# Ten row-tile buffers for eight, with the two parameter rows staged in the last two

**Profiler page.** The page is one execution under the profiler, slowest core; times in us unless marked ns, Lnnn a source line. Parts: engine busy times, 40 slices in busy tenths (PEclk is TensorE's granted clock), DMA queues, the critical chain, the costliest instruction groups (busy, mean ns, idle before and its releaser), DMA issues.

```text
span 1256.1 us, 1763 instructions
## 1 busy us (share of the span) xinstructions
PE 27.6 (2%) x32; PEld 10.5 (1%) x32; DVE 1127.0 (90%) x385; ACT 31.9 (3%) x137; POOL 0.2 (0%) x4
## 2 busy tenths in 40 slices
PE   8000000000000000000000000000000000000000
PEld 3000000000000000000000000000000000000000
DVE  1999999999998999899989999899989999899984
ACT  1000000000000000000000000000000000000000
POOL 0000000000000000000000000000000000000000
DMA  9899999999999999999999999999999999999999
GB/s 390 362 434 430 430 434 430 430 433 431 429 434 431 429 434 430 430 433 431 430 433 431 429 434 430 430 434 430 430 433 431 429 434 430 430 434 430 430 432 388
DMA packets 36870, 536.94 MB, mean 427 GB/s; under 512 B 4098, under 2 KB 4098, under 8 KB 4098
## 3 DMA queue, kind: packets, MB, share of 16 engines
q1 hardware_dynamic: 18434, 268.46, 50.1%
q10 hardware_dynamic: 18434, 268.46, 49.9%
HBM read 268.47 MB, written 268.44 MB: 427 GB/s over the span
## 4 chain that ended last, share of the span: by engine, by line
DMA 69%; DVE 19%; issue 8%; PE 2%; DVEq 0%; SPq 0%; ACTq 0%
DMA out_y<-x 50%; DMA x<-in_r_X 19%; DVE products L93 11%; DVE x L98 8%; PE bias_all L77 1%; PE bias_all L84 1%; DVEq L25 0%; DMA alphas_row<-in_L_rec_alphas 0%; SPq L59 0%; ACTq L127 0%; DVEq L92 0%; DVEq L107 0%
## 5 line engine op out<-in xcount | busy, mean ns | idle before, releaser
L93 DVE SCALAR_TENSOR_TENSOR products<-x,alphas_all 128x4096 f32<-128x4096 f32 x128 | 566.0, 4422 | 110.1 <-DMA x<-in_r_X 83.5
L98 DVE SCALAR_TENSOR_TENSOR x<-x,gain,bias_all 128x4096 f32<-128x4096 f32 x128 | 572.8, 4475 | 0.0
L124 ACT ACTIVATE gain<-dot 128x1 f32<-128x1 f32 x128 | 26.0, 203 | 1184.8 <-DVE products L93 1184.8
L77 PE MATMUL bias_all<-alphas_row,ones 1*128 1x512 f32 x16 | 14.0, 1064 | 4.0 <-DMA alphas_row<-in_L_rec_alphas 4.0
L84 PE MATMUL bias_all<-bias_row,ones 1*128 1x512 f32 x16 | 13.9, 1056 | 0.0
L93 DVE DVE_READ_ACCUMULATOR products<-x,alphas_all 128x1 f32 x128 | 10.4, 81 | 0.0
L84 PEld LDWEIGHTS bias_all<-bias_row,ones 1*128 1x128 f32 x16 | 5.3, 332 | 8.3 <-issue 7.8
L77 PEld LDWEIGHTS bias_all<-alphas_row,ones 1*128 1x128 f32 x16 | 5.1, 329 | 11.3 <-issue 11.3
L133 ACT COPY alphas_all<-bias_all 128x512 f32<-128x512 f32 x8 | 4.7, 586 | 11.4 <-PE bias_all L77 11.4
L133 ACT ACT_TABLE_LOAD x1 | 1.3, 1283 | 1.3 <-PEq L159 1.3
L101 DVE MEMSET ones<- 1x128 f32 x1 | 0.2, 165 | 0.8 <-PEq L159 0.8
## 6 DMA issues: line engine op xcount, KB each, us to landing
x<-in_r_X SPq DMA_DIRECT2D x128, 2048.0 KB, 15.7
out_y<-x ACTq DMA_DIRECT2D x128, 2048.0 KB, 43.1
alphas_row<-in_L_rec_alphas SPq DMA_DIRECT2D x1, 16.0 KB
bias_row<-in_L_rec_bias ACTq DMA_DIRECT2D x1, 16.0 KB
```

What stands on the lines that cost most here:

```text
L77: nc.tensor.matmul(bias_all[:, c], ones[:], alphas_row[:, c], start=True, stop=True).then_inc(alphas_spread, 1)
L93: nc.vector.scalar_tensor_tensor(products[:], x[s][:], 1.0, alphas_all[:], ALU.mult, ALU.mult, accum_out=dot[:, s:s + 1]).then_inc(dot_don ...
L98: nc.vector.scalar_tensor_tensor(x[s][:], x[s][:], gain[:, s:s + 1], bias_all[:], ALU.mult, ALU.add).then_inc(scaled, 1)
L124: nc.scalar.activation(gain[:, s:s + 1], dot[:, s:s + 1], ACT.Copy, bias=1.0).then_inc(gain_ready, 1)
```

**Timings so far.**

| what | before |
|---|---|
| median of 3 runs (lowest to highest) | 1258.51 us (1257.43 to 1258.93) |
| profiled execution | span 1256.1 us (the profile gives it no other time) |
| VectorE busy | 1127.0 us, 90% of the span |
| two passes of VectorE over a tile | 4422 and 4475 ns |
| bytes moved, mean rate over the span | 536.94 MB, 427 GB/s |
| load, issue to landing (median) | 15.7 us |
| store, issue to landing (median) | 43.1 us |
| VectorE's idle time before its first pass, waiting on loads | 110.1 us, of which 83.5 us |

**Task.**

```python
xa = X @ alphas
val = X * xa[:, None]
return val + bias + X        # each row: x * (1 + x . alphas) + bias
```

**Modification.** The buffers are ten, and twelve full rounds of ten tiles are followed by a tail of eight tiles. The alphas row lies in partition 0 of the tenth buffer and the bias row in that of the ninth, so their own storage is gone. Both rows are loaded from ACT's queue, alphas first, each as 16 pieces of 256 elements; SP's queue starts with the tiles. SP issues eight tiles at once and the ninth and tenth when the bias has been spread. VectorE's and ScalarE's loops run over full rounds and then over the tail. R is 1, so the inner loops over j run once.

```diff
-    TILES = ROWS // P
-    SLOTS = 8
-    ROUNDS = TILES // SLOTS
+    R = 1
+    BLOCKS = ROWS // (P * R)
+    SLOTS = 10
+    ROUNDS = BLOCKS // SLOTS
+    TAIL = BLOCKS - ROUNDS * SLOTS
     BANK = 512
     BANKS = D // BANK
+    SPRAY = 16
 
-    x_tiles = X.rearrange("(t p) d -> t p d", p=P)
-    out_tiles = out.rearrange("(t p) d -> t p d", p=P)
-    alphas_dram = alphas.rearrange("(o d) -> o d", o=1)
-    bias_dram = bias.rearrange("(o d) -> o d", o=1)
+    x_blocks = X.rearrange("(t p r) d -> t p (r d)", p=P, r=R)
+    out_blocks = out.rearrange("(t p r) d -> t p (r d)", p=P, r=R)
+    alphas_dram = alphas.rearrange("(o k d) -> o k d", o=1, k=SPRAY)
+    bias_dram = bias.rearrange("(o k d) -> o k d", o=1, k=SPRAY)
 
...
-        x = [sb(f"x{s}", [P, D]) for s in range(SLOTS)]
         alphas_all = sb("alphas_all", [P, D])
+        x = [sb(f"x{s}", [P, R * D]) for s in range(SLOTS)]
+        ones = sb("ones", [1, P])
         products = sb("products", [P, D])
-        alphas_row = sb("alphas_row", [1, D])
-        bias_row = sb("bias_row", [1, D])
-        ones = sb("ones", [1, P])
-        dot = sb("dot", [P, SLOTS])
-        gain = sb("gain", [P, SLOTS])
+        dot = sb("dot", [P, SLOTS * R])
+        gain = sb("gain", [P, SLOTS * R])
+
+        alphas_row = x[SLOTS - 1][0:1, :]
+        bias_row = x[SLOTS - 2][0:1, :]
 
...
         @block.sync
         def _(sp):
-            def load(tile, s):
-                sp.dma_start(x[s][:], x_tiles[tile]).then_inc(x_loaded[s], 16)
+            def load(b, s):
+                sp.dma_start(x[s][:], x_blocks[b]).then_inc(x_loaded[s], 16)
 
-            sp.dma_start(alphas_row[:], alphas_dram).then_inc(row_loaded[0], 16)
-            for s in range(SLOTS):
+            for s in range(SLOTS - 2):
                 load(s, s)
+            sp.wait_ge(bias_spread, BANKS)
+            load(SLOTS - 2, SLOTS - 2)
+            load(SLOTS - 1, SLOTS - 1)
             with sp.Fori(1, ROUNDS) as r:
                 for s in range(SLOTS):
-
                     sp.wait_ge(x_stored[s], r * 16)
                     load(r * SLOTS + s, s)
+            for s in range(TAIL):
+                sp.wait_ge(x_stored[s], ROUNDS * 16)
+                load(ROUNDS * SLOTS + s, s)
...
+            ROUND_ROWS = SLOTS * R
+
+            with dve.Fori(0, ROUNDS) as r:
                 for s in range(SLOTS):
-                    n = (s + 1) % SLOTS
-                    dve.wait_ge(x_loaded[n], r * 16 + 16 * (1 + (s + 1) // SLOTS))
-                    take_dot(n, r * SLOTS + s + 1)
-                    dve.wait_ge(gain_ready, r * SLOTS + s + 1)
-                    scale(s)
+            for s in range(TAIL):
+                for j in range(R):
+                    n = s * R + j + 1
+                    if n < TAIL * R:
+                        if n % R == 0:
+                            dve.wait_ge(x_loaded[n // R], (ROUNDS + 1) * 16)
+                        take_dot(n // R, n % R, ROUNDS * ROUND_ROWS + n)
+                    dve.wait_ge(gain_ready, ROUNDS * ROUND_ROWS + n)
+                    scale(s, j)
...
-            act.dma_start(bias_row[:], bias_dram).then_inc(row_loaded[1], 16)
+            act.dma_start(alphas_row.rearrange("o (k d) -> o k d", k=SPRAY), alphas_dram).then_inc(row_loaded[0], 16)
+            act.dma_start(bias_row.rearrange("o (k d) -> o k d", k=SPRAY), bias_dram).then_inc(row_loaded[1], 16)
...
+            K = SLOTS * R
+            with act.Fori(0, ROUNDS) as r:
                 for s in range(SLOTS):
-                    act.wait_ge(dot_done, r * SLOTS + s + 2)
-                    add_one((s + 1) % SLOTS)
-                    act.wait_ge(scaled, r * SLOTS + s + 1)
+                    for j in range(R):
+                        n = s * R + j + 1
+                        act.wait_ge(dot_done, r * K + n + 1)
+                        add_one(n % K)
+                    act.wait_ge(scaled, r * K + (s + 1) * R)
                     store(r * SLOTS + s, s)
...
```

More of the change, by code:

```diff
@@ L103, in _ @@
             dve.wait_ge(x_loaded[0], 16)
-            take_dot(0, None)
+            take_dot(0, 0, None)
             dve.wait_ge(bias_spread, BANKS)
-            with dve.Fori(0, ROUNDS - 1) as r:
+            ROUND_ROWS = SLOTS * R
+            with dve.Fori(0, ROUNDS) as r:
                 for s in range(SLOTS):
-                    n = (s + 1) % SLOTS
-                    dve.wait_ge(x_loaded[n], r * 16 + 16 * (1 + (s + 1) // SLOTS))
-                    take_dot(n, r * SLOTS + s + 1)
-                    dve.wait_ge(gain_ready, r * SLOTS + s + 1)
-                    scale(s)
@@ L121, in _ @@
+            for s in range(TAIL):
+                for j in range(R):
+                    n = s * R + j + 1
+                    if n < TAIL * R:
+                        if n % R == 0:
+                            dve.wait_ge(x_loaded[n // R], (ROUNDS + 1) * 16)
+                        take_dot(n // R, n % R, ROUNDS * ROUND_ROWS + n)
+                    dve.wait_ge(gain_ready, ROUNDS * ROUND_ROWS + n)
+                    scale(s, j)
         @block.scalar
         def _(act):
-            def add_one(s):
-                nc.scalar.activation(gain[:, s:s + 1], dot[:, s:s + 1], ACT.Copy, bias=1.0).then_inc(gain_ready, 1)
@@ L126, in store, with add_one @@
-            def store(tile, s):
-                act.dma_start(out_tiles[tile], x[s][:]).then_inc(x_stored[s], 16)
-            act.dma_start(bias_row[:], bias_dram).then_inc(row_loaded[1], 16)
+            def add_one(k):
+                nc.scalar.activation(gain[:, k:k + 1], dot[:, k:k + 1], ACT.Copy, bias=1.0).then_inc(gain_ready, 1)
+            def store(b, s):
+                act.dma_start(out_blocks[b], x[s][:]).then_inc(x_stored[s], 16)
+            act.dma_start(alphas_row.rearrange("o (k d) -> o k d", k=SPRAY), alphas_dram).then_inc(row_loaded[0], 16)
@@ L135, in _ @@
             add_one(0)
-            with act.Fori(0, ROUNDS - 1) as r:
+            K = SLOTS * R
+            with act.Fori(0, ROUNDS) as r:
                 for s in range(SLOTS):
-                    act.wait_ge(dot_done, r * SLOTS + s + 2)
-                    add_one((s + 1) % SLOTS)
-                    act.wait_ge(scaled, r * SLOTS + s + 1)
-                    store(r * SLOTS + s, s)
-            for s in range(SLOTS):
[L143 to L150, removed]
+                    for j in range(R):
+                        n = s * R + j + 1
+                        act.wait_ge(dot_done, r * K + n + 1)
+                        add_one(n % K)
+                    act.wait_ge(scaled, r * K + (s + 1) * R)
+                    store(r * SLOTS + s, s)
+            for s in range(TAIL):
+                for j in range(R):
+                    n = s * R + j + 1
+                    if n < TAIL * R:
+                        act.wait_ge(dot_done, ROUNDS * K + n + 1)
+                        add_one(n)
+                act.wait_ge(scaled, ROUNDS * K + (s + 1) * R)
+                store(ROUNDS * SLOTS + s, s)
+            for s in range(SLOTS):
+                act.wait_ge(x_stored[s], (ROUNDS + (1 if s < TAIL else 0)) * 16)
 def kernel(**inputs):
```

24 lines of the change are left out of this document (13 added, 11 removed).

**Forecast.** The prediction took the kernel to be bound by its transfers at about 431 GB/s; 1258.5 less 4.8 (hole) less 0.4 (earlier first tile) gave 1253.3 us. It forecast 1253.2 us, between 1251 and 1256, with chance 0.86 of faster by over 0.2%.

**Effect.** The edit hardly moved the run time (-0.39%).

| what | after |
|---|---|
| median of 5 runs (lowest to highest) | 1252.82 us (1252.42 to 1254.41) |
| ratio to the kernel before, from all runs and not from the two medians, 95% interval | 0.9961, 0.9950 to 0.9972 |
| profiled execution | 1254.41 us, span 1252.6 us |
| VectorE busy | 1125.9 us, 90% of the span |
| bytes, mean rate over the span | 536.94 MB, 429 GB/s |

The change made the kernel faster by 0.28 to 0.50%. Over five runs of each kernel the means differ by 4.8 us (1258.15 and 1253.35), the medians by 5.7. The windows of the kernel after stand against the earlier trace rows; the columns are the same.

What follows compares the result with a forecast made beforehand.

Steps and rivals of the forecast that it cites:

- Only starved time counts: Whole kernel: VectorE, busy 90 of 100 us, has slack; only bytes, rate and starved DMA time set the end; rate stays.
- The hole, 4.8 us, would close whole: Behind the prologue, 41 to 56 us: engines starve until the first reload, losing 4.8 us, all of which the change returns.
- Two loads, 9.7 us of transfer: Ninth and tenth loads, 4.2 MB, sent near 32 us, feed engines to 51 us alone, about 56 with the first store.
- The rows' transfers, 0.4 us: At the start: SP issues its first row tile some 0.4 us sooner without the alphas transfer ahead of it.
- The tail is unchanged: At the end: VectorE's last scaling is done by 1238 us and queued stores drain at full rate to 1253.
- The way to slower, late alphas: Prologue: alphas pieces land behind the eight loads, 37 us late, for about 1280 us; chance of slower 0.03.
- 9 us of slack: Prologue, chain of the rows through PE near 28 us: the load's hidden slack there is 9 us.
- The sum: Whole kernel: 1258.5 less 4.8 for the hole less 0.4 for the earlier first tile is 1253.3 us.

**Why the prediction was right.**

**The main cause.** The kernel is faster because its DMA engines no longer starve once, at 47 to 53 us. With eight buffers the bytes of the prologue's loads and of the first store were through near 47 us, and the next load had to wait until that store had landed, at 49.4 us; between 48 and 50 us the engines moved 8 GB/s. The ninth and tenth buffers let two more loads go at 31.07 us, and that stretch now runs at 426 GB/s. Held back until the first store had landed, with everything else of the change in place, those two loads gave the hole back (4.0 us lost against 431 GB/s) and the kernel took 1257.05 us, where the changed kernel took 1252.8 and 1254.1 (medians of two sets of five) and the kernel before 1258.5.

**Only starved time counts: right.** The prediction said that VectorE, busy for 90% of the time, had slack, and that the steady rate would not move. The rate is 432 against 431 GB/s with ten buffers. With ten buffers but the two added loads held it was 432 too, and the kernel took 1257.05 us, no better beyond noise than the kernel before. More tiles in flight only lengthen the queue of stores (43.1 us to landing before, 61.5 after), so depth by itself is worth nothing measurable here.

**The hole, 4.8 us, would close whole: right, and the size nearly.** The trace gives 4.9 us lost before and 0.5 after. The prediction gave all of it to the two loads. That step was mis-sized: about 3.5 us is theirs (4.0 with them held, 0.5 with them free), and 0.9 us was gone without them, once the rows' transfers were moved. Two loads, 9.7 us of transfer by the prediction's estimate, were also more than was needed; with only the ninth sent early 0.1 us was lost from 44 to 56 us, and the kernel took 1254.26 us.

**The rows' transfers, 0.4 us: mis-sized.** The prediction gave 0.4 us for a first tile that is issued sooner, with the alphas row off its queue. With eight buffers and only these transfers moved, the trace shows 0.4 us at the start and 0.9 us off the hole, 1.3 together, and the median fell by 0.9 us (1258.41 to 1257.47), though its interval includes no change. Each of 16 engines lands a share of a store, and the reload of the first buffer waits for the slowest of them: in the kernel before it went out at 49.39 us, when the last share had landed. There that engine was 0.95 us behind the next one; with both rows on ACT's queue it was 0.19 us behind (0.51 in the run with the two loads held). The spreading of alphas began 0.7 us sooner, and the other engines' shares landed 0.45 us sooner. Each of these lags is from one execution, and by what the rows' transfers hold that engine back was not tested. The Trainium skill says why the slowest counts, in "DMA: Bandwidth & Descriptors", section "Why a DMA increments its semaphore by 16 and not by 1": the engines of one transfer finish independently, and only the full 16 mean that all data has landed. The landing records agree, with 16 landings to each tile.

**The tail is unchanged: not steady enough to say so.** The prediction let the queued stores drain to the end as before. Against 431 GB/s the stretch from 1240 us on lost 3.1 us before, and in the changed kernel 4.3 us in one execution and 2.6 in another. The difference between those two is one engine, which lands its last share 2.2 or 0.1 us behind the next one; in the kernel before it was 1.5. It accounts for the gap between the two profiled executions (1254.41 and 1252.53 us); that it also splits the other eight times of the changed kernel is likely and not shown. That the engine is late because it carried both rows was tested with the rows as 32 packets of 1 KB: the lag was 2.6 us, and with the rows whole it could be 0.1, so that does not set it. What does stays open.

**The way to slower, late alphas: not met.** The prediction feared that the pieces of alphas would land behind the eight loads, 37 us late, for 1280 us. The two rows written as 16 pieces went as one 16 KB packet each, and alphas landed sooner, not later. With the pieces truly apart PE started 4.3 us later, at 7.73 us. The hole stayed closed, and the kernel took 1254.81 us, 0.75 and 2 us over the two medians of the changed kernel, of which some 0.3 us was lost from 6 to 36 us and the rest is unexplained. The prediction claimed 9 us of slack, by which the spreading of the rows could be late before the loads run out. For the hole it holds at 4.3; more was not tried.

**The sum.** 1258.5 less 4.8 less 0.4 gave 1253.3 us. The kernel took 1252.82 and 1254.06 in two sets of five, 1253.44 over all ten. The traces give 4.4 us back in the hole, by the loads and the rows' transfers together, and 0.4 us at the start: 4.8 us against the 5.2 of the sum. The tail took 1.2 us of it in one execution and added 0.5 in the other. The size is right for the reason given; that the median came within half a microsecond is luck, as single executions lie up to 2 us apart.

**What to carry to other kernels.**

A kernel bound by its transfers can run at full rate for nearly all of its time and still lose several microseconds to one hole, where the loads issued ahead run out before the first store has released a buffer: compare the length of the prologue's loads with the time of the first reload, and look for the one window where the rate falls. Add just enough loads to span it; here one was enough, and depth beyond it changed nothing in the steady stretch. Look at the packet counts before believing that a transfer was cut in pieces: neighbouring pieces of a row went as one packet.

**What the runs showed of the hardware.**

- A transfer (a row of 16 KB) whose 16 pieces lay next to each other on both sides went as one packet of 16384 bytes. Interleaved with another row it went as 16 packets of 1024 bytes, and in that kernel PE started on alphas at 7.73 us instead of 3.40: a small transfer in 16 parts arrived later than in one, beside the same tile loads.
- At full share the 16 engines do not stay in step. The last of a store's shares landed 0.1 to 2.6 us behind the next one at the end of the runs, differently in two executions of one kernel, from 0.1 to 2.2 us. Between those two the span differed by 1.9 us, so nearly all of the lag went into the time.
- One dip was not explained: with both loads sent early the rate is 377 GB/s from 44 to 47 us, in both profiled executions of the changed kernel; with only the ninth sent early, or with the rows' pieces apart, it is 426. It costs 0.4 us, most of what the hole has left.
